# Source columns in three of four pairs, 32 by ScalarE and 48 joins by VectorE, in a graph layer

**Profile.** How to read it: one execution, slowest core, us unless ns; L and a number is a source line. 1 busy time by engine, 2 the same in 40 slices (tenths; PEclk the granted TensorE clock), 3 DMA queues, 4 the chain that set the end, 5 groups by cost and what they waited for, 6 DMA issues and landing times. The chain is left out here.

```text
span 2459.1 us, 35326 instructions
## 1 busy us (share of the span) xinstructions
PE 1561.2 (63%) x8744; PEld 1436.7 (58%) x8744; DVE 1114.0 (45%) x4860; ACT 969.9 (39%) x6697; POOL 1480.1 (60%) x1576
## 2 busy tenths in 40 slices
PE   6677666566576666665665665666665666666656
PEld 6666565565565565565555555655665555555555
DVE  5345444444444444444444444444444444444442
ACT  3134433443434443434334334334334344344342
POOL 5655665666666566666656666665656665666663
PEclk8786676776767677777677777776767777767766
DMA  8343343443333333433433333433333333333331
GB/s 223 105 113 97 95 99 79 99 98 81 99 94 85 96 96 84 99 93 85 99 81 98 97 82 96 99 83 95 99 81 98 89 91 96 87 93 97 82 91 31
DMA packets 102736, 232.74 MB, mean 95 GB/s; under 512 B 47018, under 2 KB 63223, under 8 KB 89917
## 3 DMA queue, kind: packets, MB, share of 16 engines
q1 hardware_dynamic: 42532, 124.03, 20.0%
q0 software_dynamic: 49952, 100.83, 16.5%
q10 hardware_dynamic: 10046, 5.59, 0.9%
HBM read 220.66 MB, written 9.60 MB: 94 GB/s over the span
## 5 line engine op out<-in xcount | busy, mean ns | idle before, releaser
L799 POOL DMA_INDIRECT gath<-table_src,idx_all x1513 | 1431.4, 946 | 915.4 <-issue 876.8
L934 PE MATMUL ps_sum<-onehot,hid 128*128 128x96 f32 x3322 | 596.0, 354 | 584.3 <-ACT rhs L1067 501.2
L934 PEld LDWEIGHTS ps_sum<-onehot,hid 128*128 128x128 f32 x3322 | 563.4, 264 | 619.9 <-issue 614.3
L516 ACT COPY col_x<-xz 64x1 f32 x5960 | 631.0, 191 | 385.5 <-issue 381.2
L914 PE MATMUL ps_pre<-rhs,lhs 128*128 128x128 f32 x3226 | 601.3, 363 | 273.1 <-issue 205.1
L914 PEld LDWEIGHTS ps_pre<-rhs,lhs 128*128 128x128 f32 x3226 | 566.7, 272 | 295.4 <-issue 226.2
L1300 DVE TENSOR_TENSOR hid<-ps_pre,gath 128x1024 f32<-128x1024 f32 x202 | 246.8, 1222 | 1080.4 <-DMA gath<-table_src,idx_all 830.6
L1105 ACT ACTIVATE hid<-hid 128x1024 f32<-128x1024 f32 x202 | 213.4, 1057 | 373.1 <-DVE hid L1300 371.9
L539 DVE TENSOR_TENSOR col_x<-xz 64x2 int32 x3366 | 265.0, 148 | 80.8 <-issue 78.0
L1271 DVE TENSOR_SCALAR_CACHE_REDUCE lhs<-lhs,place 96x1024 f32<-96x1024 int32 x208 | 262.6, 1263 | 76.5 <-remote 35.8
L1263 DVE TENSOR_TENSOR onehot<-ps_iota,dst_rel 128x768 f32<-128x768 f32 (+1 forms) x209 | 196.9, 942 | 0.1
(11 more groups left out here) (136 smaller groups left out, 672.2 us busy)
## 6 DMA issues: line engine op xcount, KB each, us to landing
lhs<-in_dst_dram SPq DMA_DIRECT2D x99, 768.0 KB
lhs<-in_edgeT_dram SPq DMA_DIRECT2D x98, 256.0 KB
gath<-table_src,idx_all POOLq DMA_INDIRECT x1513
table_src<-gath SPq DMA_DIRECT2D x12, 512.0 KB
xwin<-in_xT_dram SPq DMA_DIRECT2D x208, 24.0 KB
lhs<-in_dst_dram SPq DMA_DIRECT2D x10, 384.0 KB
out_dram<-late_b ACTq DMA_DIRECT2D x48, 64.0 KB, 2.3
xz<-in_xT_dram ACTq DMA_DIRECT2D x4, 512.0 KB, 10.5
```

The lines of the kernel that those rows point to most:

```text
L516: ins = copy(col_x[:, k, start + n + j:start + n + j + 1], col)
L799: pool.indirect_dma_start(gath[0:m, k, j * H:(j + 1) * H], None, table_src, src_by_tile(p, j, m)).then_inc(gathered[k], 16)
L934: nc.tensor.matmul(bank[:, 0:WIN], hid[0:m, k, j * H:(j + 1) * H], hot(k, j, m), start=(j == 0), stop=(m == TAIL or j == PT - 1))
```

**Timings so far.**

| | before |
|---|---|
| median of 3 runs | 2457.28 us |
| the profiled execution's own time / its span | 2460.79 us / 2459.1 us |
| granted TensorE clock, share of full | 0.72 |
| PE busy | 1561.2 us (63%) |
| VectorE (DVE) busy, instructions | 1114.0 us (45%), 4860 |
| ScalarE (ACT) busy, instructions | 969.9 us (39%), 6697 |
| GpSimd (POOL) busy, instructions | 1480.1 us (60%), 1576 |

**Reference program.**

```python
msg_in = concatenate([nodes[row], nodes[col], edge_features], axis=-1)   # row: source, col: destination
messages = relu(msg_in @ mW1 + mb1) @ mW2 + mb2
aggregated = segment_sum(messages, col, num_segments=12500)
upd = relu(concatenate([nodes, aggregated], axis=-1) @ uW1 + ub1) @ uW2 + ub2
x = layernorm(x + upd)
```

**Change tried.** Pairs with columns are three of four rather than every other one (99 pairs become 148). Of the 128 columns of such a pair ScalarE copies 32 (before 60), and VectorE makes 96 by 48 joins (before 68 by 34), 24 joins in either batch (before 16 for `p + 2` and 18 for `p + 1`). The rest of the code is as it was.

```diff
-COL_EVERY = 2
+COL_OF, COL_IN = 4, 3
 COL_TILE = PT - 1
-COL_ACT = 60
-COL_LOADS = (12, 16, 12, 12, 8)
-COL_DVE = 32
+COL_ACT = 32
+COL_LOADS = (12, 12, 8)
+COL_DVE = 48
 COL_GROUP = 6
 DVE_FROM = COL_ACT
...
         def has_cols(p):
 
-            return COL_FROM <= p < PAIRS and (p - COL_FROM) % COL_EVERY == 0
+            return COL_FROM <= p < PAIRS and (p - COL_FROM) % COL_OF < COL_IN
```

More of the change, by code:

```diff
@@ L116 @@
 assert NC == 256 and N < 1 << 14 and XC % NC == 0 and RING + WIN <= 5 * 2 * NC
-assert TAIL <= DVE_FROM and (LAST_PAIR - COL_FROM) % COL_EVERY == 0 and TWOS % 2 == 0 and TWOS >= RAW + SLOTS
+assert TAIL <= DVE_FROM and (LAST_PAIR - COL_FROM) % COL_OF < COL_IN and TWOS % 2 == 0 and TWOS >= RAW + SLOTS
 assert N == 2 * (CHUNKS * NP + LAST) and N == 4 * (XN * 2 * P + XLAST) and ENDS == 3
```

**Outcome.** The edit saved 0.74% of the run time.

The changed kernel takes 2436.16 us (median of 10 runs, 2432.97 to 2450.57), the kernel before 2457.63 us (10 runs): a ratio of 0.9926, with a 95% interval of 0.9905 to 0.9948, or 18 us less (13 to 23) where 56 us less were forecast. The medians themselves differ by 21 us.

The account below looks back on a forecast made before the run. GpSimd, issuing one indirect gather per tile of 128 edges, was taken as the bound; 49 fewer gathers save 54 to 61 us, so 2457 - 58 is 2399, and lost slack makes it 2402 us, range 2385 to 2475.

Parts of the forecast that it names:

- a few microseconds lost to slack: Whole kernel: lost slack raises the forecast from 2399 to 2402 us.
- The direction: Whole kernel: faster, with chance 0.66, against 0.11 within 0.5% and 0.23 slower.
- The gathers' worth: GpSimd: 49 gathers fall away at 1.11 to 1.25 us each, 54 to 61 us less if GpSimd stays the bound.
- The step that failed: VectorE, tight steps: 3.45 us of waiting absorbs about 2.4 us more joins and 0.6 us issue; nearly all gain arrives.
- The second batch: VectorE, two steps of four: a second batch of 24 joins between two additions costs some 0.6 us of issue.
- The joins: VectorE: 7104 joins in place of 3366 at 79 ns, 294 us more busy, 1.5 us per pair on average.
- The rival: VectorE: 96 register addresses cost 4 to 5 us per pair beyond slack; step near 12 us, about 2570 us; slower 0.23.
- ScalarE was relieved as forecast: ScalarE: copies 4756 columns in place of 5960 and is relieved.

**Why the prediction was wrong.**

The forecast was 2402 us, from 2457 us less 54 to 61 us for 49 gathers, with a few microseconds lost to slack. The direction was right, the size was a third of it: 18 us less by the ratio, at 2436.16 us.

**The gathers' worth was right.** GpSimd issues the gathers one after the other and bounds the kernel before; 49 fewer at 0.95 us and 0.30 us of issue are 61 us, and in the trace after they are gone, and the others take 0.95 us each as before.

**The step that failed** is the one on VectorE's slack. It held that VectorE's longer steps "just fit, and a step that overruns is caught up by the next, since gathers run up to four pairs ahead", so that nearly all of the gain would arrive. It asked only whether VectorE would hold up GpSimd by way of the four slots of buffers. It did not: a pair's batch of seven or eight gathers waits for VectorE's addition of four pairs back, and that had ended 13 us or more earlier. But VectorE's lateness had another way to the gathers. It makes TensorE late (in the worst cases it waits 5.5 us and more for `lhs`, the operand that VectorE prepares; 360 us in all in place of 56 us), TensorE's steps release SyncE's load of edge features and destinations for two pairs, 1 MB at once, and that load shares the DMA engines with the gathers. In the kernel before it mostly came at a batch's start and was over by its end: 2 loads of 97 came in a batch's last 6 us. In the changed kernel 42 came there. The batch's last gather then lands late, and GpSimd waits for exactly that landing before the next batch.

**The main cause, with its number:** 77 us of later landings and starts of the batches of gathers, 56 and 21 us, gave back most of the gain, 94 us (61 us of gathers and the 33 us below), and left 17 us by the traces. Five runs show it. With those 1 MB loads cut to a sixteenth of their bytes the changed kernel took 0.966 of the kernel before in place of 0.993, while the kernel before with the same cut took 0.997. With the loads made to wait for a landing, and nothing left out, the changed kernel took 0.978. With a third of VectorE's column work (8 joins per batch in place of 24, 16 registers loaded in place of 48) it took 0.963, so VectorE is the source. And the kernel before, its work untouched and only the loads delayed into the last part of a batch, took 1.075, 185 us more.

**A term that was mis-sized:** VectorE makes the columns by joins of two, in two batches per pair. The second batch was put at some 0.6 us of issue, and each join at 79 ns. The joins came as reckoned: 292 us more busy, 294 forecast. But each batch first loads 48 column positions into registers at 66 ns each, 3.2 us, and VectorE's loads grew from 467 to 974 us, 2.6 us per pair beside the 1.5 us reckoned for the joins. In the kernel before most of this ran under instructions already under way, and 66 us lay open before the joins and the small addition L1327; after the change it was 381 us, and 653 us with the rest of the issue time in these two places. That the register loads rather than the joins made VectorE late is argued from these rows; no run reduces one without the other. VectorE's waiting for gathers before its addition went from 5.3 us per pair to 0.9 us.

**A term that nobody forecast:** the kernel before lost 33 us in 15 stalls, behind every twelfth pair, in which GpSimd started 3.3 us after the landing of the batch before and not 1.1 us. In the changed kernel there is none. That part of the 18 us is luck: without it the sum would be 61 us less and 77 us more, a kernel slower by an estimated 16 us. With one more instruction per pair on GpSimd the stalls stayed where they were; the cause is open.

**The rival** that the prediction named, VectorE as the bound near 12 us per pair and 2570 us, did not come about. VectorE did come close to being the bound, but at a lower time than that rival gave it: when the 1 MB loads were made later or small, its addition started 12 to 19 us behind the next batch's first gather on average (0.9 us in the changed kernel), and the kernel still took 0.978 and 0.966 of the kernel before. ScalarE was relieved as forecast (148 us less busy); that this shortened nothing is not tested by itself.

**What to carry to other kernels.**

Slack isn't only a question of buffers. Where an engine runs later, ask which transfers it releases and what they will meet: a bulk load costs almost nothing at the start of a batch of small gathers (8 us or nothing over all loads) and some 1.9 us each near its end (185 us over 97 loads), if the next batch waits for the landing. If the releasing engine's phase can't be held, tie the load's start to the batch, which gave 37 us here; splitting the load is another way, not tried here. And price register loads as work of the engine's queue, here 66 ns for each register, beside the instructions that use them; what runs under other work or a wait today adds to the time when that cover is gone.

**What the runs showed of the hardware.**

- Loading registers from a table in SBUF takes 2.1 us for 32 and 1.1 us for 16 on VectorE, in its queue, 66 ns a register (592 loads, 974 us in the changed kernel).
- A 1 MB load issued 3 to 4 us before the end of a batch of gathers makes the last gather land some 3.1 to 3.4 us after the end of its instruction, and not 1.24 us (means of 79 such loads in the kernel before with delayed loads, and of 7 in the changed kernel); the 946 ns of the gather instructions themselves don't change.
- While such a load moves, the gathers in the other DMA queue get little: 31 KB in the middle 3.7 us of a load in the kernel before, where they average 40 KB per us.
- In the kernel before GpSimd starts 2.2 us later than usual behind every twelfth pair, 15 times, in all four of its versions that were traced, and never in the four versions of the changed kernel. One more semaphore increment per pair left that in place and cost 12 us. The cause is open.
